# A graph attention stage: its first tables made and scattered in four parts instead of two, index work moved into the layer norms, and rare longer lists handled in groups of four

**Profiler page.** The page is one execution under the profiler, slowest core; times in us unless marked ns, Lnnn a source line. Parts: engine busy times, 40 slices in busy tenths (PEclk is TensorE's granted clock), DMA queues, the critical chain, the costliest instruction groups (busy, mean ns, idle before and its releaser), DMA issues.

```text
span 2373.4 us, 25026 instructions
## 1 busy us (share of the span) xinstructions
PE 1753.1 (74%) x9065; PEld 794.3 (33%) x9114; DVE 1656.3 (70%) x2631; ACT 742.4 (31%) x1261; POOL 604.3 (25%) x633
## 2 busy tenths in 40 slices
PE   2655732138978688999991279798779999888889
PEld 0333421133234343444440112334332222234432
DVE  7999999995655678767764575683465555576566
ACT  2400200006611122333331245321356666500053
POOL 1000000007741778777774730000000000000000
PEclk8755665558989799999996579899789999989989
DMA  9400000000000720111111000100000000000000
GB/s 395 181 1 1 1 0 0 0 24 14 14 17 19 20 75 14 27 24 22 29 22 32 9 5 1 28 0 1 1 4 1 1 1 1 8 1 0 0 5 32
DMA packets 55213, 60.98 MB, mean 26 GB/s; under 512 B 39173, under 2 KB 49077, under 8 KB 52661
## 3 DMA queue, kind: packets, MB, share of 16 engines
q1 hardware_dynamic: 36692, 52.16, 7.5%
q0 software_dynamic: 18400, 7.24, 2.7%
HBM read 19.24 MB, written 40.11 MB: 25 GB/s over the span
## 4 chain that ended last, share of the span: by engine, by line
PE 36%; DVE 29%; POOL 21%; issue 10%; ACT 1%; DMA 1%; POOLq 0%; DVEq 0%; ACTq 0%
DVE keys L2433 15%; POOL rows L2159 13%; PE bank L927 8%; PE bank L552 7%; PE bank L589 7%; POOL keys L2315 5%; POOL wide L2182 3%; PE bank L489 2%; DVE x_pair L1486 2%; PE bank L457 2%; PE bank L574 2%; DVE keys L2431 1%; DVE wide L495 1%; PE bank L585 1%; PE bank L1629 1%
## 5 line engine op out<-in xcount | busy, mean ns | idle before, releaser
L838 DVE TENSOR_TENSOR hid<-hid,bank 128x512 f32<-128x512 f32 (+1 forms) x320 | 272.9, 894 | 213.8 <-PE bank L574 212.2
L2433 DVE TENSOR_TENSOR keys<-keys 128x1024 f32<-128x1024 f32 (+1 forms) x388 | 353.3, 952 | 7.3
L1629 PE MATMUL bank<-weights_even,wide 128*128 128x512 bf16 x1401 | 349.9, 383 | 2.7 <-ACT wide L1638 0.2
L2159 POOL DMA_INDIRECT rows<-scratch_row,src_i x306 | 319.7, 1045 | 93.3 <-issue 93.3
L688 ACT ACTIVATE hid<-bank,weights_odd 128x512 f32<-128x512 f32 x448 | 280.7, 684 | 169.9 <-PE bank L552 168.2
L552 PE MATMUL bank<-wide,weights_odd 64*128 64x512 f32 x896 | 269.4, 682 | 17.3 <-ACT hid L688 17.1
L589 PE MATMUL bank<-hid,weights_odd 128*64 128x512 f32 x896 | 243.1, 623 | 0.5 <-DVE hid L838 0.5
L1683 DVE TENSOR_REDUCE wide<-bank 128x32 f32<-128x1024 f32 x119 | 145.3, 1222 | 118.8 <-PE bank L1629 118.1
L1629 PEld LDWEIGHTS bank<-weights_even,wide 128*128 128x128 bf16 x1428 | 141.1, 99 | 158.5 <-issue 6.9
L1638 ACT CAST wide<-bank 128x384 bf16<-128x384 f32 x238 | 102.0, 480 | 251.1 <-PE bank L1614 251.1
L2315 POOL DMA_INDIRECT keys<-scratch_sorted,weights_odd x128 | 122.1, 954 | 221.2 <-DVEq L2486 179.7
(11 more groups left out here) (448 smaller groups left out, 2426.6 us busy)
## 6 DMA issues: line engine op xcount, KB each, us to landing
scratch_sums<-wide SPq DMA_DIRECT2D x12, 2048.0 KB, 36.0
scratch_sums<-sums SPq DMA_DIRECT2D x17, 384.0 KB, 2.8
rows<-scratch_row,src_i POOLq DMA_INDIRECT x306, 2.4
scratch_start<-wide SPq DMA_DIRECT2D x2, 2048.0 KB, 9.5
a_dst_e<-scratch_start SPq DMA_DIRECT2D x1, 4096.0 KB, 13.8
keys<-scratch_sorted,weights_odd POOLq DMA_INDIRECT x136, 2.3
x_pair<-in_x SPq DMA_DIRECT2D x1, 2048.0 KB, 7.7
edge_i<-in_L_ffn_edge_index SPq DMA_DIRECT2D x1, 2048.0 KB, 12.5
```

The source lines that it names most:

```text
L838: v.tensor_tensor(blocks, blocks, bank[4 + b][:, :].unsqueeze(1).broadcast_to([P, KS, 512]), ALU.mult).then_inc(S("scaled"), 1)
L1629: m = nc.tensor.matmul(out_bank[:, :], near_hot_t[:, k % 4, b * P:(b + 1) * P], near_tab[:, i, b, :], start=False, stop=(b == 1 and i == 2))
L2159: g.indirect_dma_start(out=far_rows[:, n % 3 * FAR + c, :], out_offset=None, in_=row_d[:, :], in_offset=at(src_i[:, col:col + 1])).then_in ...
L2433: m = v.tensor_tensor(o, p, q, op)
```

**Old kernel.**

| what | us |
|---|---|
| median of three runs | 2378.76 |
| the profiled execution, and its span | 2375.11, 2373.4 |
| busy: PE, DVE, ACT, POOL | 1753.1, 1656.3, 742.4, 604.3 |
| share of the chain that ended last: PE, DVE, POOL, issue | 36%, 29%, 21%, 10% |
| POOL's row gathers (x306): busy, idle before | 319.7, 93.3 |
| VectorE makes the places | 721.79 to 735.93 |
| first one-hots of the pairs | 804.21 |
| granted clock of TensorE from 864 to 1282, and from 1282 to 1307 | 0.96, 0.50 |

**Computes.**

```python
x = x + conv_L1(_ln_c(x))                       # block-circulant 3x3 convolution
t = t + ffn_L1(_ln_t(t), ...)
# inside ffn_L1, with HEADS = 4, NUM_EXPERTS = 4, M = Bc * Nc
h = (x_flat @ W_gat).reshape(M, HEADS, NUM_EXPERTS)
loops = jnp.arange(M, dtype=edge_index.dtype)
src = jnp.concatenate([edge_index[0], loops])
dst = jnp.concatenate([edge_index[1], loops])
a_src = (h * att_src).sum(-1)
a_dst = (h * att_dst).sum(-1)
e = jax.nn.leaky_relu(a_src[src] + a_dst[dst], negative_slope=0.2)
e_max = jax.ops.segment_max(e, dst, num_segments=M)
ee = jnp.exp(e - e_max[dst])
denom = jax.ops.segment_sum(ee, dst, num_segments=M)
alpha = ee / (denom[dst] + 1e-16)
msg = h[src] * alpha[:, :, None]
agg = jax.ops.segment_sum(msg, dst, num_segments=M).reshape(M, HEADS * NUM_EXPERTS) + b_gat
scores = _layernorm(agg, ln_gamma, ln_beta).reshape(M, HEADS, NUM_EXPERTS).mean(1)
# top 2 of the scores weigh four gelu experts on x
```

**Change tried.** h, a_src, a_dst and their tables are made in four parts of 16 columns. The first two are made between groups 9 and 14 of the convolution, the third by TensorE amid the last norms and by VectorE behind them. GpSimd waits for each part before it scatters its 16 columns. The stores of the tables are queued before the weights of the next stage. The sources of the edges are unpacked in the convolution's last step, and the codes of the one-hots amid the last norms; the table for the one-hot matmuls is made in two halves. The scans begin at pair 14 instead of 20 and the lists open from pair 18 instead of 24. The loop over longer lists takes four in a pass: an outer conditional holds three of them and an inner one for the fourth. GpSimd no longer waits for the messages of the 17th list ahead of this loop.

```diff
 NEAR = 14
 FAR = WIN - NEAR
 PAIRS = FIXED * NEAR // 2
-MORE = (NW - FIXED + 1) // 2
+GROUPS = (NW - FIXED + 3) // 4
 FLOOR = -3.0e38
...
                 if st == 6:
                     router_tensor(pe, 7, 5)
                 ln_var(pe, st + 1, 7)
+                if late is not None:
+                    late()
                 ln_back(pe, st + 1, 6)
                 ln_back(pe, st + 1, 7)
                 if st == 6:
...
             v.tensor_tensor(x, bank[3][:, 0:IMG], x, ALU.add).then_inc(S("conv_add"), 1)
             if st != 4:
                 ln_scale(v, st + 1, 5)
+                if late is not None:
+                    late()
                 ln_recip(v, st + 1, 6)
                 ln_recip(v, st + 1, 7)
                 ln_scale(v, st + 1, 6)
...
         def by_image(ap):
-            return ap.rearrange("p (b h t) -> p h b t", b=B, h=2)
+            return ap.rearrange("p (b h t) -> p h b t", b=B, h=4)
         def by_half(ap):
-            return ap.rearrange("p (h b t) -> p h b t", b=B, h=2)
+            return ap.rearrange("p (h b t) -> p h b t", b=B, h=4)
         def graph_h_tensor(pe, i):
             pe.wait_ge(*weights_in(3))
-            for t in range(16 * i, 16 * i + 16):
+            for t in range(8 * i, 8 * i + 8):
                 pe.wait_ge(S("chan"), at(3, "chan") + t // 4 + 1)
-                m = nc.tensor.matmul(bank[4 + i][:, (t % 16) * 32:(t % 16) * 32 + 32], n_pair[:, t * P:(t + 1) * P], W[3, "w_gat"], start=True, stop=True)
+                m = nc.tensor.matmul(bank[4 + i % 2][:, (t % 8) * 32:(t % 8) * 32 + 32], n_pair[:, t * P:(t + 1) * P], W[3, "w_gat"], start=True, stop=True)
             m.then_inc(S("s3_turned_t"), 1)
         def graph_h_vector(v, link, i):
             H16 = HEADS * GE
-            part = slice(i * HNT, (i + 1) * HNT)
+            part = slice(i * QNT, (i + 1) * QNT)
             v.wait_ge(*weights_in(3))
             v.wait_ge(S("s3_turned_t"), i + 1)
-            link(v.tensor_copy(h_tok[:, part, 0:H16].rearrange("p (b t) f -> p t b f", b=B), bank[4 + i][:, :].rearrange("p (t b f) -> p t b f", b=B, f=H16)))
-            prod16 = a_dst_e[:, 0:HNT * GE, :].rearrange("p (t g) h -> p t (g h)", g=GE)
+            link(v.tensor_copy(h_tok[:, part, 0:H16].rearrange("p (b t) f -> p t b f", b=B), bank[4 + i % 2][:, 0:256].rearrange("p (t b f) -> p t b f", b=B, f=H16)))
+            prod16 = a_dst_e[:, 0:QNT * GE, :].rearrange("p (t g) h -> p t (g h)", g=GE)
             for att, dst in (("att_src", h_tok[:, part, H16:ROW]), ("att_dst", a_dst[:, part, :])):
-                link(v.tensor_tensor(prod16, h_tok[:, part, 0:H16], W[3, att].unsqueeze(1).broadcast_to([P, HNT, H16]), ALU.mult))
+                link(v.tensor_tensor(prod16, h_tok[:, part, 0:H16], W[3, att].unsqueeze(1).broadcast_to([P, QNT, H16]), ALU.mult))
                 link(v.tensor_reduce(dst, prod16.rearrange("p t (h g) -> p t h g", g=GE), AX, ALU.add))
             v.sem_inc(S("s3_tok"), 1)
...
         def blocks_in_use(eng):
             eng.wait_ge(S("pairs"), 1)
-            return [eng.value_load(blocks_i[0:1, b:b + 1], min_val=0, max_val=MORE) for b in range(2)]
+            return [eng.value_load(blocks_i[0:1, b:b + 1], min_val=0, max_val=GROUPS) for b in range(2)]
         def beyond(i, b):
-            return nc.s_assert_within(FIXED + 2 * i + b, FIXED, NW - 1)
+            return nc.s_assert_within(FIXED + 4 * i + b, FIXED, NW - 1)
         def each_block(eng, body):
             used = blocks_in_use(eng)
-            with eng.Fori(0, MORE) as i:
-                for b in range(2):
-                    with eng.If(i < used[b]):
+            with eng.Fori(0, GROUPS) as i:
+                with eng.If(i < used[0]):
+                    for b in range(3):
                         body(i, b)
+                    with eng.If(i < used[1]):
+                        body(i, 3)
             return used
         col_iota = wide[:, 10752:10752 + EPP]
         list_of = chan_mem[:, TOK // 2:TOK].bitcast(BF16)
-        SCAN, OPEN, STEP = 20, 24, 7
+        WIDE = 20
+        SCAN, OPEN, STEP = 14, 18, 7
         def graph_order():
...
         def near_bank(q):
-            return 2 + 2 * (q % 2 if q < SCAN else q % 3)
+            return 2 + 2 * (q % 2 if q < WIDE else q % 3)
         def near_before(q):
...
                     a.wait_ge(S("near_g"), k - 3)
                 nc.scalar.copy(near_hot_t[:, k % 4, :], bank[k % 2][:, 0:3 * P]).then_inc(S("near_turned"), 1)
-        def near_table(v, link):
-
-            rest = hot_words[:, 0:2 * 512]
-            h5 = h_tok[:, :, 0:HEADS * GE].rearrange("p (h b t) f -> p b f h t", h=2, b=B)
+        def near_table(v, link, half):
+
+            rest = hot_words[:, 0:512]
+            h5 = h_tok[:, half * HNT:(half + 1) * HNT, 0:HEADS * GE].rearrange("p (h b t) f -> p b f h t", h=2, b=B)
             for b in range(B):
-                link(v.tensor_copy(rest[:, b * 512:(b + 1) * 512].rearrange("p (f h t) -> p f h t", h=2, t=16), h5[:, b]))
+                link(v.tensor_copy(rest[:, b * 256:(b + 1) * 256].rearrange("p (f h t) -> p f h t", h=2, t=8), h5[:, b]))
+            rest = rest.rearrange("p (c n) -> p c n", n=16)
             for i in range(3):
-                part = near_tab[:, i, :, :].rearrange("p b n -> p (b n)")
+                part = near_tab[:, i, :, :].rearrange("p b (f n) -> p (b f) n", n=32)[:, :, 16 * half:16 * half + 16]
                 link(v.tensor_copy(part, rest))
                 if i < 2:
                     link(v.tensor_tensor(rest, rest, part, ALU.subtract))
+
+        def near_floor(v, link):
+
+            link(v.memset(hot[:, :, 2 * P + 32:3 * P], 0.0))
             link(v.tensor_scalar(near_bias.rearrange("p (f n) -> p f n", n=32), ident[:, 0:32].unsqueeze(1).broadcast_to([P, 16, 32]), -1.0, -FLOOR, ALU.add, ALU.mult))
         def near_codes(v, link):
...
             link(v.tensor_copy(near_code[:, 0, :], lo))
             link(v.tensor_scalar(blocks(hi), src, 7, 31, ALU.logical_shift_right, ALU.bitwise_and))
             link(v.tensor_copy(near_code[:, 1, :], hi))
-            link(v.memset(hot_words, 0.0))
         def near_hot(v, q):
...
             link(v.tensor_copy(by_half(spec_n), by_image(counted[:, NT:NB])))
             link(v.tensor_scalar(limits, list_w, float(WIN * P), None, ALU.mult))
+            groups = limits[:, FIXED:].rearrange("p (i b) -> p i b", b=4)
+            for b in range(1, 4):
+                link(v.tensor_copy(groups[:, :, b], groups[:, :, 0]))
             link(v.memset(limits[:, 0:FIXED], -1.0))
+            link(v.memset(limits[:, NW:], float(2 * EPP * P)))
             link(v.tensor_scalar(limits, limits, total, None, ALU.is_lt))
             link(v.tensor_reduce(span[:, 1:2], limits, AX, ALU.add))
-            link(v.tensor_reduce(span[:, 2:4], limits[:, FIXED:].rearrange("p (i b) -> p b i", b=2), AX, ALU.add))
+            link(v.tensor_reduce(span[:, 2:4], limits[:, FIXED:].rearrange("p (i b) -> p b i", b=4)[:, 0:4:3, :], AX, ALU.add))
             link(v.tensor_copy(blocks_i[:, 0:2], span[:, 2:4]))
             link(v.tensor_copy(blocks_i[:, 2:3], span[:, 1:2]))
             v.sem_inc(S("pairs"), 1)
...
                 g = beyond(i, b)
                 nth = v.snap(g + 1)
                 step = stepper(nth)
-                after = v.snap(2 * i + b + 3)
+                after = v.snap(4 * i + b + 3)
                 at = bass.ds(g * WIN, WIN)
-                v.wait_ge(s_gath[b], (i + 1) * (16 * WIN))
-                v.tensor_copy(idx_ring[:, b, :], src_i[:, bass.ds((g + 2) * WIN, WIN)]).then_inc(S("s3_idx_next"), 1)
+                ring = b % 2
+                v.wait_ge(s_gath[ring], (2 * i + b // 2 + 1) * (16 * WIN))
+                v.tensor_copy(idx_ring[:, ring, :], src_i[:, bass.ds((g + 2) * WIN, WIN)]).then_inc(S("s3_idx_next"), 1)
                 v.wait_ge(S("s3_idx_next"), after)
-                inner(logits(slice(0, WIN), rows[:, b, :, :], at), LOGITS, g)
+                inner(logits(slice(0, WIN), rows[:, ring, :, :], at), LOGITS, g)
                 opening(step, nth, g, True)
                 v.wait_ge(S("s3_share"), nth)
-                step("s3_msg", messages(slice(0, WIN), rows[:, b, :, :]))
+                step("s3_msg", messages(slice(0, WIN), rows[:, ring, :, :]))
                 closing(step, nth)
             for q in range(3):
                 near_hot(v, q)
-            v.wait_ge(S("s3_turned_t"), 3)
+            v.wait_ge(S("s3_turned_t"), 5)
             link(v.memset(list_rows[NT:P, :], 0.0))
             link(v.tensor_copy(list_rows[0:NT, :], bank[6][0:NT, 0:P]))
             v.sem_inc(S("s3_list_rows"), 1)
...
-        def graph_sync(sp):
-            rows_v = row_d.rearrange("(b h t p) f -> p h b t f", b=B, h=2, p=P)
-            adst_v = adst_d.rearrange("(b h t p) f -> p h b t f", b=B, h=2, p=P)
-            for i in range(2):
+                for q in range(2):
```

(85 more changed lines are left out.)

**Estimate beforehand.** The prediction took GpSimd as the bound where the change acts. 18 to 19 us from earlier scatters and row gathers plus 14 us from the tail's loop make 33 us together, giving 2346 us, range 2337 to 2358.

**Outcome.** Faster: a run takes 1.3% less time than it did.

The changed kernel took 2347.84 us (median; 2343.34 to 2352.17 in four runs) where the kernel before took 2379.77 us: a ratio of 0.9867, 95% interval 0.9843 to 0.9892. The forecast was 2346 us in 2337 to 2358. The profiled execution took 2343.34 us, with a span of 2341.6 us against 2373.4 us.

What follows compares the result with a forecast made beforehand.

Steps and rivals of the forecast that it cites:

- The scatters start near 738 and the row gathers at 848: GpSimd's a_dst scatters start near 738, ending near 835; row gathers wait for the lists' last step, starting 16 us earlier.
- 18 to 19 us at the last list: First part of the sum: row gathers start 16 us earlier and the 2.69 us segment-table wait goes, 18 to 19 us.
- Opening the lists six pairs earlier keeps VectorE ahead: In the list stage, opening the lists six pairs earlier keeps VectorE ahead of GpSimd's gathers; no size given.
- That GpSimd is the bound: Where the change acts, GpSimd bounds the kernel: 64 scatters and 307 gathers until 1280.4, with one pause of 2.69 us.
- one-hot pairs: VectorE's one-hot pairs in the list stage keep their pace; no size given.
- 14 us from the loop: Second part, the tail: twelve passes of one branch, begun without waiting for the last messages, hide behind the store: 14 us.
- The gathers of segment ends only move: In the merge, the 64 end gathers behind the loop only move, and VectorE's rest work stays hidden.
- The sum of 33 us: Whole gain forecast: 18 to 19 us from the earlier scatters and 14 us from the tail, together 33 us.
- its two large terms: The sum's two parts: 18 to 19 us from earlier scatters and row gathers, 14 us from the loop in the tail.
- The longer skipped bodies: The other side, in the loop over longer lists: longer skipped bodies might make each branch twice as dear.
- the 2383 us: Kernel time if branches cost twice as much, the norms grow by 4 us and gathers still start at 864.
- The other two signs of that side: Besides dearer branches: h's pieces and the codes lengthen the norms by 4 us, and gathers still start at 864.

**Why the prediction was right.**

**The main cause.** The gain of about 32 us (2379.77 to 2347.84) comes from two waits on GpSimd's path: its scatters of a_dst start some 32 us sooner, and its loop over longer lists takes half the time and hides behind a store. They add up at GpSimd's first gather of segment ends (the "end gathers"), where the graph stage hands on. With the scatters held at 772.9, where they started before the change, and all else as changed, the kernel took 2367.94 us, and the end gathers started at 1292.01 instead of 1272.96: the earlier scatters are worth 19.05 us there. With the loop put back as it was, they started at 1288.75: 15.79 us. The loop's change alone, made to the kernel before, moved them from 1306.50 to 1293.16, by 13.34 us, and the median from 2383.04 to 2368.94 us. Both together moved them by 33.54 us. How the gain divides is read from these starts: with the loop put back the whole time, 2359.28 us, was a ratio of 0.9896 for 0.9867, and the two intervals overlap.

**The scatters start near 738 and the row gathers at 848.** So the forecast had it, and they started at 741.16 and at 847.28. The scatters ended at 834.36, where 835 was forecast, though the pause was for the second quarter of h (4.97 us before 766.50) and not for the third. The forecast took 16 us and not 30 from the earlier scatters because another step of VectorE, the one that compares each edge's token with the one before, also has to be done before a row gather. In the changed kernel it ended at 846.43, and GpSimd idled 12.91 us for it. With this step moved two pairs ahead the gathers started at 839.36, which settles that it was the bound.

**18 to 19 us at the last list.** The forecast had the last list open that much sooner, and it was 19.55 us, 1262.46 for 1282.01. 306 row gathers, with the one load among them, took 413.6 us (847.28 to 1260.90) after 416.3 us (864.11 to 1280.44), and the 2.69 us pause for the segment table made the difference.

**Opening the lists six pairs earlier keeps VectorE ahead.** This was right, but it had no price in the sum, and it should have had one. With the lists opened as late as before and the scatters early, the end gathers started 10.44 us later: over half of what the scatters bring there hangs on it, though the whole time, 2352.10 us (ratio 0.9871 for 0.9867), doesn't show it. Neither edit brings the whole alone: early opening with late scatters brought 0.50 us at the last list, and early scatters with late opening brought 8.61 us at the end gathers (1283.40 for 1292.01). The reason is two paces close to each other: VectorE closes a list every 24.8 us, GpSimd gathers one in 23.5 us and may be at most three lists ahead. The estimate made before that run, 5 us at most, was too small: GpSimd gains 1.3 us on every list until it meets VectorE, and it was held before each of the last seven.

That GpSimd is the bound, with which the forecast begins, is only just true after the change. VectorE waited 1.07 us for the rows of the last list instead of 12.38. Its one-hot pairs nearly kept their pace, as forecast (445.0 us from the first reduction of a pair to the last, 441.3 before), but the last came only 1.5 us sooner (1252.6 for 1254.1), so VectorE had little left to give. When the row gathers were let start another 7.92 us sooner, at 839.36, the end gathers came only 1.58 us sooner, and VectorE no longer waited for rows at the last list.

**14 us from the loop.** The forecast was that twelve passes of one conditional, begun without waiting for the last messages, hide behind the store of the last sums. The loop's conditionals were never taken, and still 24 passes of two took GpSimd 20.9 us and VectorE 19.26; 12 passes of one took GpSimd 9.9 us and VectorE 10.53. So the halving is worth 11 us for GpSimd. With only GpSimd's wait for the last messages put back, the end gathers started 4.44 us later, 1.37 us of it at the last list already: begun ahead of that wait, the 9.9 us hide behind the store of the last sums, which lands 3.7 us after they are ready (1269.28 and 1272.96).

The Trainium skill, Advanced Engine Details and Errata, section Control Flow Timing, gives about 51 ns for a branch and 108 ns for a compare and branch. An estimate by that page, three of each for a pass of two conditionals (its two and the loop's own), is 0.48 us, or 11.4 us for 24 passes; the traces here have 19.26 to 20.9 us, so the measurement decides: about 0.8 to 0.87 us a pass. Which instructions fill a pass the profile doesn't show.

**The gathers of segment ends only move.** So the forecast had it, with all that follows them, and this step was off by 4.4 us in the profiled execution. They moved by 33.54 us, but the last step of the second half's gates by 29.1 us, since TensorE ran the first four groups of expert matmuls at 1.2 GHz instead of the first two, and VectorE does the second half of the merge in turn with them: from the first of these matmuls to that second half it took 20.89 us instead of 17.20. Two variants of the changed kernel, one with the old loop and one with the token comparison moved ahead, had two slow groups and took 16.70 and 16.82 us, so the loss need not come with the change. 2.7 us came back in the rest of the kernel. The sum of 33 us came within 1.1 us of the measured 31.9 us (2379.77 less 2347.84) because its two large terms were right; the loss, and that over half of it came back, were not foreseen, and so far the closeness is luck.

**The longer skipped bodies.** The danger named was that a branch over a longer body costs twice as much. Counted by conditional it came: VectorE's idle time was 19.27 us for 48 skipped conditionals before, 0.40 us each, and 10.53 us for 12 in the changed kernel, 0.88 us each (8.40 us with the loop alone on the kernel before, 0.70 each). Counted by pass the price hardly moved, from 0.80 to 0.88 us. No run here tells the two apart. Either way the loop took about half its time, since a quarter of the conditionals at twice the price is still a half; so this danger could not have brought the 2383 us that the forecast set beside it. The other two signs of that side did not come: the first one-hots of the pairs were made at 799.90 instead of 804.21, so what the norms may have grown by was more than won back, and the row gathers started 16.83 us sooner.

**What to carry to other kernels.**

Price a wait by everything that has to be done behind it: when one of two releasers is moved 30 us ahead, the gain ends at the other one, and a list of what the waiting engine needs gives that number before anything is built. Where two engines run a ring of buffers at nearly the same pace, starting the faster one sooner pays in full only if the slower one starts sooner too, so move them together and look at which one waits at the end. A loop over cases that don't occur is not free: here it cost 19 to 21 us on each of the two engines that were measured. Count its passes, widen them, and begin the loop while something else is being waited for.

**What the hardware showed beside it.**

The time until TensorE's clock rises differs between profiles of the same work. The windows of the changed kernel, with the granted clock as PEclk behind the engines' busy times:

```profile
1341.00:1353.00 12.00, 11.88 (x40) 3.65 (x40) 3.85 (x6) 6.58 (x10) 9.20 (x10) 0.50 0.10 12
1357.00:1363.00 6.00, 6.00 (x26) 1.44 (x26) 3.76 (x8) 3.81 (x5) 0.00 (x1) 1.00 0.02 2
```

For 12 us TensorE was busy throughout and still at 0.50, which is 1.2 GHz; a few microseconds later it was at 1.00, which is 2.4 GHz. In the kernel before two groups of these matmuls ran at the lower level, in the changed kernel four, in the run with the scatters held five. The Trainium skill, TensorE: Matmul & The Clock Gate, Part 1, says that the number of matmuls at the lower clock varies from run to run of one kernel; the profiles here agree as to a change between kernels, with two to five groups, and none of them shows one kernel twice.

GpSimd's gathers lengthen while VectorE scans. The timeline of the kernel before:

```profile
902.79 4.42 DVE L1870 TENSOR_TENSOR_SCAN a_dst_e<-keys,a_dst_e 128x2048 f32<-128x2048 f32 x1
903.39 4.58 POOL L2159 DMA_INDIRECT rows<-scratch_row,src_i  x1 [0.30 <-issue]
...
908.90 4.42 DVE L1870 TENSOR_TENSOR_SCAN a_dst_e<-keys,a_dst_e 128x2048 f32<-128x2048 f32 x1
909.52 4.55 POOL L2159 DMA_INDIRECT rows<-scratch_row,src_i  x1 [0.31 <-issue]
```

A gather that takes 0.94 us elsewhere took 4.58 and 4.55 us beside a scan of 4.42 us, and the same happened once for each of the four scans in every trace: the list of 18 gathers around them was busy 31.49 us for about 18.0 us elsewhere. In the changed kernel with the scans begun six pairs later, the four long gathers came later with them, from 891.42 on instead of 871.13. What the two engines share there was not tried.
